# Attention with side work on TensorE regrouped: two visits per group of heads become one

## The diff under test

Only the table of side work is changed. OT and MT are both done at the end of step 2 of a group, OT first; NT0 and NT1 both at the end of step 5 of group 0; WO0 and WO1 both at the end of step 5 of group 1. The banks of the ring are given out anew in the new order. The first group of all (its MT in step 5) and the epilogue stay.

```diff
 PLAN = {
-    (0, 1): ["MT"], (0, 2): ["OT"], (0, 4): ["NT0"], (0, 6): ["NT1"],
-    (1, 1): ["MT"], (1, 2): ["OT"], (1, 4): ["WO0"], (1, 6): ["WO1"],
-    (2, 1): ["MT"], (2, 2): ["OT"],
-    (3, 1): ["MT"], (3, 2): ["OT"],
+    (0, 2): ["OT", "MT"], (0, 5): ["NT0", "NT1"],
+    (1, 2): ["OT", "MT"], (1, 5): ["WO0", "WO1"],
+    (2, 2): ["OT", "MT"],
+    (3, 2): ["OT", "MT"],
 }
```

## The program it belongs to

```python
q = _lora_linear(x, Wq, bq, Aq, Bq); k = x @ Wk.T + bk; v = _lora_linear(x, Wv, bv, Av, Bv)
scores = jnp.einsum('bhqd,bhkd->bhqk', q, k) / np.sqrt(D)
weights = jax.nn.softmax(scores, axis=-1)
out = jnp.einsum('bhqk,bhkd->bhqd', weights, v)
out = out.transpose(0, 2, 1, 3).reshape(B, T, C)
return out @ Wo.T + bo
...
x = x + attention(xn) + experts(xn)
```

## The kernel as it stood

| what | value |
|---|---|
| median of 3 runs | 850.68 us (848.76 to 857.15) |
| the profiled execution | 846.45 us, span 844.4 us |
| granted TensorE clock, mean | 0.927 |
| PE busy | 745.8 us (88%) |
| DVE (VectorE) busy | 602.9 us (71%) |
| ACT (ScalarE) busy | 418.0 us (50%) |
| POOL (GpSimd) busy | 254.3 us (30%) |
| longest shares of the chain that ended last | PE 72%, DMA 15%, DVE 5% |

### Its profile

How to read it: one execution, slowest core, us unless ns; L and a number is a source line. 1 busy time by engine, 2 the same in 40 slices (tenths; PEclk the granted TensorE clock), 3 DMA queues, 4 the chain that set the end, 5 groups by cost and what they waited for, 6 DMA issues and landing times.

```text
span 844.4 us, 18608 instructions
## 1 busy us (share of the span) xinstructions
PE 745.8 (88%) x5074; PEld 433.8 (51%) x5075; DVE 602.9 (71%) x1241; ACT 418.0 (50%) x865; POOL 254.3 (30%) x311
## 2 busy tenths in 40 slices
PE   2967766675699999999589999999999999999997
PEld 2644444441388888888433344443444444344443
DVE  5655545545477777777377998989899898989941
ACT  0232222231033333333134786868778686877874
POOL 4254444434000000000004540533608153360814
PEclk9999887888599999999855999999999999999999
DMA  5377777776523333333715352464554446455320
GB/s 175 115 234 221 209 206 210 203 209 190 164 92 103 102 106 99 102 103 105 153 60 108 85 148 71 101 148 115 125 126 117 98 102 147 114 125 126 70 72 25
DMA packets 86168, 109.43 MB, mean 130 GB/s; under 512 B 12244, under 2 KB 61430, under 8 KB 86134
## 3 DMA queue, kind: packets, MB, share of 16 engines
q1 hardware_dynamic: 79414, 91.71, 39.4%
q0 software_dynamic: 6144, 16.79, 8.1%
q10 hardware_dynamic: 576, 0.52, 0.2%
HBM read 63.36 MB, written 45.09 MB: 128 GB/s over the span
## 4 chain that ended last, share of the span: by engine, by line
PE 72%; DMA 15%; DVE 5%; SPq 4%; issue 2%; ACT 2%; POOL 0%; ACTq 0%; DVEq 0%; POOLq 0%
PE o_ps L764 18%; PE s_ps L708 18%; PE st_ps L752 15%; DMA qk_scr<-qk_lo 13%; PE s_ps L664 7%; PE st_ps L654 3%; PE st_ps L639 2%; SPq L363 2%; PE st_ps L692 2%; SPq L378 1%; DVE qk_lo L953 1%; ACT qk_hi L834 1%; DVE work L947 1%; PE st_ps L646 1%; PE o_ps L723 1%
## 5 line engine op out<-in xcount | busy, mean ns | idle before, releaser
L905 ACT ACTIVATE probs<-st_ps 128x512 f32<-128x512 f32 x512 | 278.2, 597 | 119.4 <-PE st_ps L752 114.2
L1127 DVE TENSOR_REDUCE nmax<-s_ps 128x2 f32<-128x1024 f32 x256 | 312.1, 1225 | 24.2 <-PE s_ps L664 21.6
L764 PE MATMUL o_ps<-probs,v_aug 128*32 128x256 f32 x2048 | 169.5, 404 | 0.2 <-ACT probs L905 0.2
L752 PE MATMUL st_ps<-stack 50*128 50x512 f32 x512 | 146.1, 514 | 1.3 <-DVE work L1157 0.5
L664 PE MATMUL s_ps<-stack 48*128 48x512 f32 x512 | 119.7, 436 | 8.5 <-issue 5.0
L1224 POOL COPY v_aug<-v_st 128x256 f32<-128x256 f32 x32 | 12.6, 400 | 320.3 <-DMA v_st<-v_scr 211.5
L752 PEld LDWEIGHTS st_ps<-stack 50*128 50x128 f32 x512 | 58.9, 189 | 93.7 <-ACT probs L905 45.0
L708 PE MATMUL s_ps<-wgu_hi,qk_hi 128*128 x288 | 104.5, 403 | 0.2 <-DVE qk_hi L1137 0.2
L764 PEld LDWEIGHTS o_ps<-probs,v_aug 128*32 128x32 f32 x2048 | 41.0, 109 | 95.8 <-ACT probs L905 52.4
L862 ACT ACTIVATE work<-s_ps 128x256 f32<-128x256 f32 x72 | 27.6, 383 | 118.6 <-PE s_ps L708 118.6
L1201 POOL DMA_INDIRECT xg_scr<-work,pos_b x64 | 63.9, 998 | 65.6 <-DVE pos_b L996 47.5
(11 more groups left out here) (147 smaller groups left out, 1022.7 us busy)
## 6 DMA issues: line engine op xcount, KB each, us to landing
stack<-qk_scr SPq DMA_DIRECT2D x128, 128.0 KB, 3.0
work<-xg_scr SPq DMA_DIRECT2D x72, 128.0 KB, 2.0
yg_scr<-work SPq DMA_DIRECT2D x72, 128.0 KB, 1.7
work<-in_x SPq DMA_DIRECT2D x16, 512.0 KB, 4.0
qk_scr<-qk_hi SPq DMA_DIRECT2D x32, 256.0 KB
qk_scr<-qk_lo SPq DMA_DIRECT2D x32, 256.0 KB
stack<-qk_scr SPq DMA_DIRECT2D x128, 64.0 KB, 3.1
v_scr<-work SPq DMA_DIRECT2D x8, 512.0 KB
```

The lines of the kernel that those rows point to most:

```text
L752: pe.matmul(st_ps[:, RING_BANK[(g, n)], :], stack[rows, g, 1, T * j + P * t:T * j + P * t + P], stack[rows, g, 0, T * j:T * j + T], start= ...
L764: last = pe.matmul(o_ps[32 * j:32 * j + 32, n:n + T // 2], v_aug[:, g, t, j, :], probs[:, t % 2, T * j + n:T * j + n + T // 2], start=(t = ...
L905: act.activation(probs[:, t % 2, T * j:T * j + T], st_ps[:, RING_BANK[(g, n)], :], ACT.Exp, scale=float(D) ** -0.5).then_inc(exp_done, 1)
L1127: dve.tensor_reduce(nmax[:, g % 2, :, k], s_ps[:, h:h + 2, :], X, ALU.max, negate=True).then_inc(max_done, 1)
```

## Timing with the edit

The kernel now needs 3.3% more time.

The changed kernel takes 882.50 us (median of 6 runs) against 849.79 us before (6 runs): a ratio of 1.0329, 95% interval 1.0283 to 1.0375, or about 28 us more. The forecast was 860.5 us in 852.5 to 866: the way was right, the size was not.

The account below looks back on a forecast made before the run. The prediction took TensorE to bound the attention, VectorE right behind: 0.55 - 0.21 = 0.34 us for each of 29 groups, 9.9 us, plus 7 times 0.1 us for NT, 10.6 us in all, giving 860.5 us, range 852.5 to 866.

Parts of the forecast that it names:

- A full TensorE decides, and no work is removed: In the attention: TensorE bounds it at 1.24 us a plain step, VectorE's maximum takes 1.23; the change removes no instruction.
- NT and WO cost next to nothing grouped: At step 5: both NT transposes together cost about 0.1 us more; both output projection halves take twice 1.93 us.
- The old wait behind MT goes, a gain of 0.21 us: Score pair behind MT: its second score no longer waits for an exponential, 0.50 us instead of 0.71, per group.
- The outputs' bank is wanted too soon: Score 7 needs the bank of OT, free at about 2.68 us after score 4; TensorE stands about 0.55 us.

## Afterwards

### Why the prediction was wrong in its size

The main cause of the 28 us is that TensorE, which is full in the attention and works in order, now stands still twice in each of 29 groups: 0.77 us for a PSUM bank that VectorE still reads, and 0.42 us for ScalarE's copy of the outputs. A plain group of heads went from 10.97 to 11.85 us; 29 x 0.88 = 25.5 us (29 groups have both pieces, OT and MT, in work). Which part of the change does it was settled by doing each alone: OT and MT grouped by themselves gave a ratio of 1.0316, NT and WO grouped by themselves 0.9980. The rest of the 28 us lies within the interval of the measurement (about 4 us either way) and was not taken apart.

- **A full TensorE decides, and no work is removed: right.** TensorE is busy 59.95 to 59.98 us of each 60 us between 500 and 800 us before, and 56.97 to 57.48 us of each 60 us between 506 and 866 us after. Its plain step of 1.24 us is the same.
- **NT and WO cost next to nothing grouped: right.** With only these grouped a batch took 49.37 us against 49.30.
- **The old wait behind MT goes, a gain of 0.21 us: the wait goes, the gain does not come.** The pair of scores of step 2 took 0.71 us before and takes 0.50 now, but the attend behind it starts no sooner, for the reason of the last point.
- **The outputs' bank is wanted too soon: right in kind, too small in size.** With OT and MT last in step 2 and three banks, score 7 (the second transposed score of step 3) takes the bank of the outputs' transposes. The forecast had 0.55 us for it; the trace shows 0.77 us. The forecast started score 7 at 0.10 us after score 6, but two scores of a pair start together when nothing holds them (the pair takes 0.50 us, as a lone one does), so the wait counts from score 6. Its own terms, a reduction until 2.01 us after score 4, then 0.29 and 0.42 us, end at 2.72 us, where it wrote 2.68. With the copy shortened, score 6 starts at 2.02 us, as forecast, the product ends at 2.73 and score 7 starts at 2.79 us, where the forecast had 2.68. In the changed kernel itself the forecast also had the wrong holder: the reduction ends at 2.01 us, as forecast, but the transposes come 0.42 us late behind the copy, so VectorE idles 0.34 us for them; what is waited for is the chain transposes, reciprocal (0.29 us to the next start), product (0.42 us), with only MT and score 6 of TensorE's work beside it. With the copy shortened the reduction and the transposes end together (605.15 and 605.12), and the wait is again 0.77 us. That a bank wait by itself can cost as much was shown with the old table of side work: score 7 given the outputs' bank, nothing moved, and the kernel took 877.36 us against 850.64, 11.84 us for a plain group. There the wait is 0.88 us, as MT does not stand beside the chain.
- **The step that was missing: the copy of the outputs.** The first attend of a group overwrites o_ps, which ScalarE must first copy to SBUF (0.59 us, begun when the last group's attend has ended). The forecast put this at nothing. The first attend came 1.66 us after the last group's last one before, and 1.66 us after it in the changed kernel, each time 0.24 or 0.25 us after the copy's end; with the copy cut to 0.27 us it came after 1.31 us (602.58 to 603.89). MT at the end of step 1 (0.21 us) and the old wait behind it (0.21 us) stood just in that gap. With both gone from there the attend of step 2 waits 0.42 us per group, 29 x 0.42 = 12 us. Half of this takes the place of the old wait, so that the forecast's gain of 0.21 us never came; the other half is MT's own time, which was covered by the copy and now is not. With the copy cut from 0.59 to 0.27 us the changed kernel's group fell from 11.85 to 11.53 us and its ratio from 1.0329 to 1.0209.

The sum per group: forecast 0.55 - 0.21 = +0.34 us. Measured +0.42 (copy) + 0.77 (bank) - 0.21 (old wait gone) - 0.10 (OT and MT take 0.69 us of TensorE together, 0.79 apart) = +0.88 us. Of the 0.54 us that the forecast was short, 0.42 is the copy and 0.22 the bank, less 0.10 for the two pieces together.

The order inside the pair is worth more than half of it: with MT before OT in the same step, and NT and WO as before, the kernel took 861.33 us against 850.64 (ratio 1.0142). Then score 7 waits for MT's bank, which VectorE frees after 0.28 and 0.28 us of work, and the pair of scores takes 0.82 us from first start to last end instead of 1.27. The copy wait stays as it was.

The Trainium skill, page "PSUM — Partial Sum Buffer", section "PSUM bank collisions raise a hardware error", says that two engines must not access the same bank and quadrant (32 partitions) at once, and that semaphores are to keep them apart by bank and quadrant or, more simply, by bank. No run here tried it without. Nor could the waits be dropped for the sake of the data, as the bank's content has to be read before it is overwritten; so the experiments changed which bank, which order and how long a copy. The page "TensorE: Matmul & The Clock Gate" of the Trainium skill, section "The mechanism" on packing small matmuls, states that matmuls start and end strictly in program order. The trace agrees: behind score 7 stand two plain scores, whose inputs and bank were ready, and they start only at 542.91, after it.

### What to carry to other kernels

Before a piece of side work is moved, ask two things: what it was covering where it stood (here ScalarE's 0.59 us copy of a single accumulator bank), and who takes its bank next where it goes. In a ring of three banks each bank comes up again after two more entries. With two pieces in a row one of these entries is the other piece, so the first piece's bank is wanted one score sooner, and the first should be the one whose reader is quickest (here MT: 861.33 us against 875.58 with OT first). Where TensorE is full, as here, such a wait counts whole in each group.

### What the hardware showed besides

The clock. The experts' stretch ends with a granted clock of 0.50 (1.2 GHz), and the attention begins at it. In the profile before, the clock is up at 1.00 (2.4 GHz) from 470 us on; in the profile after it is still at 0.50 in the window from 486 us. Windows, with TensorE's, its weight load's, VectorE's, ScalarE's and GpSimd's busy us (x instructions), granted clock, DMA share and GB/s; first before, then after:

```profile
450.00:460.00 10.00, 10.00 (x57) 3.67 (x53) 8.23 (x14) 4.84 (x10) 5.45 (x8) 0.50 0.61 127
460.00:470.00 10.00, 10.00 (x72) 3.47 (x65) 6.74 (x6) 5.85 (x12) 3.61 (x6) 0.66 0.79 180
470.00:480.00 10.00, 10.00 (x100) 3.87 (x97) 9.85 (x13) 8.14 (x16) 9.37 (x5) 1.00 0.22 53
```

```profile
466.00:476.00 10.00, 10.00 (x56) 3.31 (x60) 5.32 (x6) 5.05 (x10) 3.70 (x5) 0.50 0.75 169
...
486.00:496.00 10.00, 10.00 (x60) 3.17 (x60) 5.98 (x5) 5.28 (x10) 4.55 (x2) 0.50 0.19 54
496.00:506.00 10.00, 9.73 (x67) 3.89 (x69) 6.94 (x10) 6.03 (x11) 0.40 (x1) 0.75 0.11 30
```

TensorE was busy 9.73 us or more of each of these windows. At the low clock it gets through about 60 instructions in 10 us, at the high one 100, so some 30 us more at 0.50 are, by these counts, 10 to 15 us of time (an estimate). The runs do not show this to be the change's doing: of its six runs three have mean clocks of 0.901 to 0.907 and took 887.55 to 893.06 us, and three have 0.926 to 0.932 and took 874.75 to 877.45 us; the kernel with only OT and MT grouped had 0.924 to 0.939, the same long groups and nearly the same ratio (1.0316). What decides when the clock comes back was not tested.
